# Zero products and masks at the head of a fused attention and expert kernel, one normalisation moved to ScalarE, local scores over two banks

## What was changed

1. TensorE begins with 14 matmuls of zeros (the cleared array kz) into a PSUM bank that is not yet in use, as soon as kz is cleared; four more follow the first two transposes and two more the product of the latent weights.
2. GpSimd writes the band mask right after the other masks, in the prologue, and clears the arrays of the second sequence (kz, v) behind that, once the scaled projection weights of the first stage are written (s_pe_ at 4), where it cleared them once the first half batch was normalised.
3. The second half batch (qh 1) is normalised by ScalarE, x * rs + shift, four activations of 128 x 128; VectorE computes the shift (one small instruction) instead of the four normalising instructions.
4. The scores of a local block are one step: two mask products of 32 rows by 512 columns, one in each bank, on different rows of TensorE, and then the four products of keys and queries; one exponential of ScalarE reads both banks. Before, each half block had its own two mask products of 128 rows by 256 columns, each followed by a product of keys and queries, and its own exponential. GpSimd copies the 32 x 32 diagonal block of far across (three copies) before the ninth global unit's end, so that 32 rows of it can mask 128 keys.

```
--- before.py
+++ after.py
@@ -199,8 +199,8 @@
     for r in range(NPAIRS):
         b, i = divmod(r, NPAIRS // B)
         at = (FIRST_LOCAL, SECOND_LOCAL)[b] + i * PAIR_HALVES
-        beside[at] += [("S", 2 * r, half) for half in range(2)] + [("E", 2 * r + i, half) for i in range(2) for half in range(2)]
-        beside[at + 2] += [("S", 2 * r + 1, half) for half in range(2)]
+        beside[at] += [("S", 2 * r)] + [("E", 2 * r + i) for i in range(2)]
+        beside[at + 2].append(("S", 2 * r + 1))
         beside[at + 5].append(("L", r, "values"))
         beside[at + 8].append(("L", r, "turn"))
         beside[at + 11].append(("L", r, "turn back"))
@@ -375,6 +375,7 @@
         s_link = sem("vector_step")
         s_plink = sem("pool_step")
         s_xn = sem("normed")
+        s_shift = sem("mean_scaled")
         s_xtp = sem("x_transposed")
         s_xts = sem("xT_written")
         s_xh = sem("x_hi_written")
@@ -553,13 +554,23 @@
                 if results_out[0]:
                     pe.wait_ge(s_yd, results_out[0])
 
+            def zero_products(count):
+
+                for _ in range(count):
+                    nc.tensor.matmul(RING[2], kz[:, 0, 0, :], kz[:, 0, 1:5, :], start=True, stop=True)
+
+            pe.wait_ge(s_zero, 1)
+            zero_products(14)
             pe.wait_ge(s_prep, 8 * 16)
             nc.tensor.transpose(SIDE[0:32, 0:128], kvd[:, :], ident).then_inc(s_pw, 1)
             nc.tensor.transpose(SIDE[:, 192:192 + E], rw_in[:, :], ident[0:E, 0:E]).then_inc(s_pw, 1)
 
+            zero_products(4)
+
             def first_weights():
                 pe.wait_ge(s_pe_, 2)
                 nc.tensor.matmul(SIDE[:, 128:192], kvdT[:, :], kvu[:, :], start=True, stop=True).then_inc(s_pw, 1)
+                zero_products(2)
 
             def weights(n):
 
@@ -736,27 +747,27 @@
                 if u - 2 >= 0:
                     pv(u - 2)
 
-            def local_scores(lt, half):
+            def local_scores(lt):
 
                 b, t = divmod(lt, T)
-                n = 2 * lt + half
-                if n == 0:
+                if lt == 0:
                     pe.wait_ge(s_ex, 2 * NU)
+                    pe.wait_ge(s_band, 7)
                 else:
-                    pe.wait_ge(s_lex, n - 1)
-                if t == 0 and half == 0:
+                    pe.wait_ge(s_lex, lt)
+                if t == 0:
                     pe.wait_ge(s_kz, 16 * KVH * (2 * b + 2))
                     for i in range(T):
                         pe.wait_ge(s_turn[i], 16 * (B + b + 1))
-                if n == 0:
-                    pe.wait_ge(s_band, 4)
-                s = LS[n % 2]
-                band = outside[:, :].rearrange("p (o q) -> p o q", o=1).to_broadcast([128, J, QW])
-                for i in range(2):
-                    nc.tensor.matmul(s[:, i * J * QW:(i + 1) * J * QW], far[:, :], band, start=True, stop=False)
-                    at = t * 128 + (2 * half + i) * WIN
-                    last = nc.tensor.matmul(s[:, i * J * QW:(i + 1) * J * QW], kz[:, b, 4 * t + 2 * half + i, :], qT[:, b, :, at:at + QW],
-                                            start=False, stop=True)
+                for half in range(2):
+                    rows = slice(32 * half, 32 * half + 32)
+                    band = outside[rows, :].rearrange("p (o q) -> p o q", o=1).to_broadcast([32, 2 * J, QW])
+                    nc.tensor.matmul(LS[half], far[rows, :], band, start=True, stop=False, skip_group_check=True)
+                for half in range(2):
+                    for i in range(2):
+                        at = t * 128 + (2 * half + i) * WIN
+                        last = nc.tensor.matmul(LS[half][:, i * J * QW:(i + 1) * J * QW], kz[:, b, 4 * t + 2 * half + i, :], qT[:, b, :, at:at + QW],
+                                                start=False, stop=True, skip_group_check=True)
                 last.then_inc(s_lsc, 1)
 
             def local_pv(r):
@@ -764,7 +775,7 @@
                 b, t0 = divmod(2 * r, T)
                 value_bank_evacuated()
                 values_out[0] = r + 1
-                pe.wait_ge(s_lex, 4 * r + 4)
+                pe.wait_ge(s_lex, 2 * r + 2)
                 if t0 == 0:
                     pe.wait_ge(s_vb[b], 16 * 16)
                 o = [LO[i * LOH:(i + 1) * LOH, :].rearrange("p (j q) -> p j q", q=128) for i in range(2)]
@@ -885,6 +896,11 @@
                 q, h = divmod(qh, 2)
                 b, ph = STAGES[q]
                 banks = q_banks(qh)
+                if k == "norm" and qh == 1:
+                    act.wait_ge(s_shift, 1)
+                    for i in range(HT):
+                        last = nc.scalar.activation(x[:, b, HT + i, :], xs[:, b, HT + i, :], ACT.Identity, scale=rs[:, 1, 0, i:i + 1], bias=mv[:, i, 1:2])
+                    last.then_inc(s_xn, 1)
                 if k == "xT":
                     if qh in BETWEEN:
                         return
@@ -916,16 +932,13 @@
                         nc.scalar.activation(P[:, u % 4, part * 1024:(part + 1) * 1024], PAIR[(2 * u + part) % 3], ACT.Exp,
                                              scale=EXP_SCALE).then_inc(s_ex, 1)
 
-            def local_job(lt, half):
-                b = lt // T
-                if lt == 0 and half == 0:
+            def local_job(lt):
+                if lt == 0:
                     act.wait_ge(s_pv, NU)
-                if lt >= 4 and half == 0:
+                if lt >= 4:
                     act.wait_ge(s_lpv, (lt - 3) // 2 + 1)
-                n = 2 * lt + half
-                act.wait_ge(s_lsc, n + 1)
-                nc.scalar.activation(local_p(lt)[:, 2 * half:2 * half + 2, :, :].rearrange("p a j q -> p (a j q)"), LS[n % 2],
-                                     ACT.Exp, scale=EXP_SCALE).then_inc(s_lex, 1)
+                act.wait_ge(s_lsc, lt + 1)
+                nc.scalar.activation(local_p(lt).rearrange("p a j q -> p (a j q)"), bank(0, 2), ACT.Exp, scale=EXP_SCALE).then_inc(s_lex, 1)
 
             def local_step(r, k):
                 if k == "values":
@@ -1003,10 +1016,13 @@
             key_after_query()
             nc.gpsimd.tensor_scalar(minus[:, :], far[:, :], -1.0 / (WSCALE * FAR), None, ALU.mult).then_inc(s_zero, 1)
 
-            pool.wait_ge(s_xn, 1)
-            nc.gpsimd.memset(kz[:, 1, :, :].bitcast(fp32), 0.0).then_inc(s_zero, 1)
-            link(nc.gpsimd.memset(v[:, 1, :, :, :], 0.0))
-            nc.gpsimd.memset(v[:, 1, :, :, HD:HD + 1], 1.0).then_inc(s_zero, 1)
+            def diagonal_blocks():
+
+                for n, (g, lo, hi) in enumerate(((0, 1, 4), (1, 0, 1), (1, 2, 4))):
+                    rows = slice(32 * g, 32 * g + 32)
+                    nc.gpsimd.tensor_copy(far[rows, 32 * lo:32 * hi].rearrange("p (c k) -> p c k", k=32),
+                                          far[rows, rows].rearrange("p (o k) -> p o k", o=1).to_broadcast([32, hi - lo, 32])).then_inc(s_band, 1)
+                    pool.wait_ge(s_band, 5 + n)
 
             def band_mask():
 
@@ -1019,9 +1035,16 @@
                     nc.gpsimd.tensor_copy(outside[32 * c:32 * c + 32, :], wide[32 * c:32 * c + 32, 32 * c:32 * c + QW]).then_inc(s_band, 1)
                     pool.wait_ge(s_band, c + 1)
 
+            band_mask()
+            pool.wait_ge(s_pe_, 4)
+            nc.gpsimd.memset(kz[:, 1, :, :].bitcast(fp32), 0.0).then_inc(s_zero, 1)
+            link(nc.gpsimd.memset(v[:, 1, :, :, :], 0.0))
+            nc.gpsimd.memset(v[:, 1, :, :, HD:HD + 1], 1.0).then_inc(s_zero, 1)
+
             def global_step(u):
                 if u == BANDED:
-                    band_mask()
+                    pool.wait_ge(s_ex, 2 * u)
+                    diagonal_blocks()
 
             steps = {"G": global_step}
             for kind, *args in SCHEDULE:
@@ -1110,7 +1133,9 @@
                     link(nc.vector.tensor_scalar(rs[:, qh % 2, 3, :], rs[:, qh % 2, 3, :], ROOT * ROOT, ROOT * RMS_EPS, ALU.mult, ALU.add))
                 if k == "std" and ph == "g":
                     rsqrt(rs[:, qh % 2, 0:2, :].rearrange("p a t -> p (a t)"), rs[:, qh % 2, 2:4, :].rearrange("p a t -> p (a t)"), 2 * HT)
-                if k == "norm" and ph == "g":
+                if k == "std" and qh == 1:
+                    nc.vector.scalar_tensor_tensor(mv[:, :, 1], mv[:, :, 0], -1.0, rs[:, 1, 0, :], ALU.mult, ALU.mult).then_inc(s_shift, 1)
+                if k == "norm" and ph == "g" and qh != 1:
                     for i, t in enumerate(ts):
                         last = nc.vector.tensor_scalar(x[:, b, t, :], xs[:, b, t, :], mv[:, i, 0:1], rs[:, qh % 2, 0, i:i + 1],
                                                        ALU.subtract, ALU.mult)
```

## The computation

```
xn = layernorm(x)                                   # (2, 1024, 128)
# branch s: two attentions, 16 query heads and 4 key/value heads of 8 features
s  = xn + global_attn(rmsnorm(xn, n1))              # causal, keys and values through a latent of 32
s  = s  + local_attn(rmsnorm(s, n2))                # each query sees the 32 keys up to itself
# branch g: 8 experts, 4 chosen for each token
logits = xn @ router.T + router_bias
w      = softmax over the top 4 logits
h      = (up + 1) * gate * sigmoid(1.702 * gate)    # gate, up = xn @ gate_up[e] + bias, clipped at 7
g      = silu(sum_e w_e * (h_e @ down[e] + bias_e))
out    = x + s * g
```

## Baseline

| what | before |
|---|---|
| time, median of 3 | 376.44 us (376.31 to 376.52) |
| time of the profiled execution | 376.39 us, span in the trace 374.5 us |
| TensorE busy | 342.2 us (91%) |
| VectorE busy | 297.8 us (80%) |
| ScalarE busy | 242.4 us (65%) |
| GpSimd busy | 11.4 us (3%) |
| chain that ended last | TensorE 65%, ScalarE 14%, VectorE 14% |
| granted TensorE clock | 1.00 in every stretch looked at |
| TensorE's first matmul | at 7.55 us |
| first exponential of the global scores | at 26.84 us |

### One profiled run, no edit

The page is one execution under the profiler, slowest core; times in us unless marked ns, Lnnn a source line. Parts: engine busy times, 40 slices in busy tenths (PEclk is TensorE's granted clock), DMA queues, the critical chain, the costliest instruction groups (busy, mean ns, idle before and its releaser), DMA issues.

```text
span 374.5 us, 6138 instructions
## 1 busy us (share of the span) xinstructions
PE 342.2 (91%) x2181; PEld 156.7 (42%) x2181; DVE 297.8 (80%) x715; ACT 242.4 (65%) x306; POOL 11.4 (3%) x30
## 2 busy tenths in 40 slices
PE   1888899999999999989999899999999999999995
PEld 1653233223223333224455445555445554545552
DVE  5987986787774785886999997799995986859774
ACT  1589998999989999995272453624437263463631
POOL 8400000000000000000000000000000000000000
PEclk9999999999999999999999999999999999999999
DMA  5940170002011032088202251030133510301000
GB/s 146 312 119 6 41 256 3 0 19 54 0 38 35 2 52 37 4 205 103 15 8 112 38 109 53 3 112 1 42 49 70 178 45 3 112 0 30 1 0 28
DMA packets 54429, 22.82 MB, mean 61 GB/s; under 512 B 40128, under 2 KB 50032, under 8 KB 54144
## 3 DMA queue, kind: packets, MB, share of 16 engines
q1 hardware_dynamic: 54400, 22.44, 25.0%
HBM read 13.16 MB, written 1.11 MB: 38 GB/s over the span
## 4 chain that ended last, share of the span: by engine, by line
PE 65%; ACT 14%; DVE 14%; issue 6%; DMA 1%; DVEq 0%; ACTq 0%
PE ps L815 16%; PE ps L689 12%; PE ps L843 11%; ACT P L916 7%; PE ps L676 5%; PE ps L631 3%; PE ps L775 3%; PE ps L704 2%; DVE P L1303 2%; ACT L944 2%; DVE P L1312 2%; PE ps L663 2%; ACT P L944 1%; PE ps L758 1%; PE ps L756 1%
## 5 line engine op out<-in xcount | busy, mean ns | idle before, releaser
L916 ACT ACTIVATE P<-ps 128x1024 f32<-128x1024 f32 x144 | 134.7, 1043 | 7.6 <-PE ps L676 7.4
L944 ACT ACTIVATE P<-ps,gub 128x512 f32<-128x512 f32 x64 | 43.2, 686 | 60.3 <-PE ps L815 59.2
L689 PE MATMUL ps<-P,v 128*32 128x512 f32 x576 | 76.3, 604 | 0.4 <-DVE oT L1273 0.2
L843 PE MATMUL ps<-P,dnT 128*128 128x512 f32 x128 | 65.5, 595 | 0.0
L1303 DVE TENSOR_SCALAR P<-ps,gub 128x512 f32<-128x512 f32 x64 | 47.7, 746 | 12.1 <-PE ps L815 12.1
L815 PE MATMUL ps<-xh,guh 128*128 128x512 f16 x128 | 48.7, 381 | 6.0 <-ACT P L944 4.4
L1312 DVE SCALAR_TENSOR_TENSOR P<-P,wb 128x512 f32<-128x512 f32 x64 | 43.7, 683 | 6.3 <-ACT P L944 6.1
L815 PE MATMUL ps<-xl,guh 128*128 128x512 f16 x128 | 48.5, 379 | 0.0
L815 PE MATMUL ps<-xh,gul 128*128 128x512 f16 x128 | 48.5, 379 | 0.0
L1315 DVE SCALAR_TENSOR_TENSOR P<-P 128x512 f32<-128x512 f32 x64 | 44.3, 692 | 2.2
L676 PE MATMUL ps<-qkT 32*128 32x512 f16 x288 | 28.5, 383 | 7.2 <-ACT P L916 7.1
(11 more groups left out here) (157 smaller groups left out, 414.8 us busy)
## 6 DMA issues: line engine op xcount, KB each, us to landing
wb<-combine_rows SPq DMA_DIRECT2D x8, 1024.0 KB, 5.9
P<-_L_ffn_gate_up_proj_dram SPq DMA_DIRECT2D x4, 512.0 KB, 6.6
vb<-kz SPq DMA_DIRECT2D x2, 1024.0 KB, 5.6
xs<-in_L_attn_hidden_dram SPq DMA_DIRECT2D x4, 256.0 KB, 3.9
P<-in_L_ffn_down_proj_dram SPq DMA_DIRECT2D x1, 1024.0 KB
qkT<-stk SPq DMA_TRANSPOSE x32, 2.5
kz<-qkT SPq DMA_DIRECT2D x16, 32.0 KB, 2.0
vb<-v SPq DMA_DIRECT2D x32, 9.0 KB, 1.9
```

Of the source, the lines that this page charges most:

```text
L689: last = nc.tensor.matmul(OB[32 * c:32 * c + 32, :], v[:, b, kt, c, :], P[:, u % 4, c * 512:(c + 1) * 512], start=first, stop=u in ENDS)
L843: nc.tensor.matmul(Y, dnT[:, r, :], up[:, m % 4, :], start=False, stop=r == E * IT - 1).then_inc(s_dn, 1)
L916: nc.scalar.activation(P[:, u % 4, part * 1024:(part + 1) * 1024], PAIR[(2 * u + part) % 3], ACT.Exp, scale=EXP_SCALE).then_inc(s_ex, 1)
L944: nc.scalar.activation(act_in[:, n % 4, :], RING[(2 * n) % 3], ACT.Silu, scale=ALPHA / ACC, bias=gub[:, e, i:i + 1]).then_inc(s_gs, 1)
```

## Forecast, written ahead of the run

It took a chain of small steps to bound the first 27 us and a nearly always busy TensorE the local scores; +0.4 +0.3 +0.2 = +0.9 us, or -0.4 us in the other reading, gave 376.9 us, range 375.2 to 378.0.

## On the chip

Slower: a run takes 1.3% more time than it did.

The changed kernel takes 381.75 us (median; 380.31 to 381.94) against 376.45 us: 1.0134 times the time before, 95% interval 1.0117 to 1.0151. It is 5.3 us slower; 376.9 us was predicted, with 378.0 us as the upper end. The profiled execution took 381.66 us, with a span of 379.9 us.

The account below looks back on a forecast made before the run.

Parts of the forecast that it names:

- the prologue at +0.7 us: First 27 us: projection evacuated 0.4 us later, plus 0.3 us for the normalisation moved to ScalarE.
- the local scores at +0.2 us: Eight feed-forward groups: TensorE time saved by narrow masks does not count, since each group ends waiting for ScalarE; +0.2 us.
- the reading that it leaned to: Whole kernel: large memsets hold VectorE's small prologue steps, evacuation 0.4 us later; sum +0.4 +0.3 +0.2 = +0.9 us.
- a second reading of -0.4 us: Whole kernel: small steps not held by memsets, evacuation 0.9 us earlier; with TensorE savings partly counting, 375.2 us.
- I count 0.0 to +0.3 us per group, +0.2 us in all.: Local scores: one exponential waits for all four products, the second block for the whole first exponential; +0.2 us in all.
- a gain of 0.2 us per block, 3.4 us in all: Local scores: masks of 32 rows, two at a time, save TensorE an estimated 0.2 us per block, 3.4 us in all.
- the projection would be done sooner: Prologue: products in about 1.5 us, query-weight scaling about 0.3 us; projection ends near 11.4 instead of 13.8 us.
- read 0.4 us later: Prologue: VectorE evacuates the projection 0.4 us later, as a small step beside a 1.8 us memset waits over a microsecond.
- Its other term: Prologue: normalisation on ScalarE, estimated 1.0 us, mostly fits its 1.01 us wait before the first exponential; costs 0.3 us.

## Looking back

### Why the prediction was wrong

The prediction had the prologue at +0.7 us and the local scores at +0.2 us in the reading that it leaned to, +0.9 us or 377.3 us; its 376.9 us lies between that and a second reading of -0.4 us. The prologue measured +1.0 us, the local scores +4.2 us: with only the prologue changed the kernel took 377.51 us, with everything 381.75 us, against 376.5 us.

**The main cause is the one exponential that reads a block's two banks.** It stands on a chain through ScalarE: scores of the second block, exponential, table load (1.28 us), SiLU, and TensorE waits at its end for the bank that the SiLU frees. Before, the first half's exponential began while TensorE still made the second half's scores. One over both banks begins only behind all four products: 1.34 us after the last expert product where it was 0.91 us, so a group took 7.89 us where it took 7.52 us. With masks of 128 rows as before, and only the exponential over two banks, the kernel took 381.3 us, all of the loss; with two exponentials and the narrow masks it took 379.2 us, 2.5 us less than the changed kernel, of which about 1.3 us is a fall of the clock that then did not come. The two losses do not add up: the narrow masks with two exponentials still cost 1.7 us over the prologue, and behind the one exponential they cost nothing more.

**The step that failed: "I count 0.0 to +0.3 us per group, +0.2 us in all."** The prediction named the right mechanism, that the exponential waits for all four products and ends at a TensorE that waits for ScalarE, but mis-sized it: eight groups at its own 0.0 to 0.3 us would be up to 2.4 us, and it entered 0.2 us without a reason. It also counted a gain of 0.2 us per block, 3.4 us in all, for TensorE from the shorter masks. That gain does not exist. From the expert product ahead of a block to the one behind it there were 1.09 us before and 1.08 us after: the pair of masks runs side by side, but about 0.1 us is lost where 128-row products give way to 32-row ones and 0.1 us where they come back. So the whole delay stayed: 0.35 us in a group, 0.73 us in the first and the fifth, where the second block also waits for the first one's whole exponential (TensorE stood 0.30 us for it); what the first lost was regained before the second.

The Trainium skill says in "TensorEngine Tiling (Array Packing)", Key Properties, that "Changing tiling mode (not just tile) drains the TensorE"; the trace agrees in that such a gap of 0.1 us stands on either side of the pair. With two exponentials and narrow masks the first exponential starts 1.12 us after the last expert product, 0.2 us later than before, with both masks and both gaps ahead of the first product; how the 1.7 us left over the prologue's cost divide between the order of the masks and the gaps is not shown.

**What the prediction did not have: the clock.** In the seventh group a result's copy stands behind the second exponential. The longer chain raised TensorE's wait there from 0.64 to 1.01 us, and behind it the granted clock was 0.50 (1.2 of 2.4 GHz) from 334 to 337 us; the fp32 transposes there took 1.06 us where they had taken 0.60 us. With four useless products in that wait the clock stayed at 1.00 and the kernel took 380.45 us: 1.3 us of the 4.2 us. The other 2.9 us are the chain itself. That the wait was needed for the fall is shown by filling it; why the clock fell here is not, since five other waits of 1.02 to 1.03 us for the SiLU, in five other groups of the same execution, brought no fall.

**The prologue: right size, half the reason.** The prediction held that the projection would be done sooner (8 products took 1.59 us where they took 3.01 us; it expected 1.5 us) but read 0.4 us later, since the moved memsets fall on VectorE's small steps. Measured: one step that took 0.33 us took 1.15 us and ended 0.03 us after the memset beside it (12.45 against 12.42 us), and VectorE finished reading the projection when it had before (ScalarE's square, which waits for it, began at 14.58 us and 14.54 us). In the trace with only the prologue changed the step caught the next memset too: it took 1.81 us, ended 0.03 us after that one, and the square began at 15.19 us. The Trainium skill, "SBUF — State Buffer", section "SBUF: two separate sides", calls the port pair that VectorE and GpSimd share "an exclusive lock, not a bandwidth split", which a GpSimd operation, or a VectorE operation in a two-port mode, holds for the whole instruction if it starts first. This step agrees in its end just behind the memset; the trace does not show its mode. With the clearing put behind the reading the step took 0.17 us, and the prologue's loss was gone: 376.2 us instead of 377.5 us, with the projection read 1.3 us sooner. That is the reason with a run behind it: the memsets ate the gain that would have paid for the normalisation.

Its other term was the normalisation on ScalarE, estimated at 1.0 us of which 0.3 us would show. It took 1.65 us. By "ScalarE: Activation LUTs" of the Trainium skill, What ACT_TABLE_LOAD costs, an activation of 128 columns with two operands per partition is an estimated 186 + 2 x 93 + 0.833 x 128 = 479 ns, four of them less three overlaps of 93 ns 1.64 us. The trace's 1.65 us agrees. It sits behind VectorE's shift and ahead of the first exponential, which began at 27.80 us instead of 26.84 us: scores were there by 26.98 us plus their length of 0.40 us, so about 0.4 us of that is the normalisation's. The rest looked like the clock, which fell to 0.50 between 16 and 19.5 us after TensorE had waited 3.3 us for VectorE and ScalarE. Filling that wait with products of zeros did not win it back: the clock stayed at 1.00, and the first exponential began at 27.82 us all the same, because VectorE's shift, ready at 26.2 us, and the 1.65 us behind it set the start.

**What stays open:** the changed local scores on the prologue of before were not run, so that the two parts add up is read from the run of the prologue alone. The changed prologue with the normalisation left on VectorE was not run either, so its own share is read from the trace. And why the clock fell only in the seventh group is not known.

### What to carry to other kernels

Before two short instructions are merged into one, look at who waits for the first of them: a merge that saves busy time on an engine that is 64% busy can lengthen the chain on which the 92% busy engine waits, since it starts only when its last input is there. A saving on products that are packed by rows has to be counted from the product ahead to the product behind, with the change of shape on either side, and not from their own length. And a wait that grows by a few tenths (here 0.37 us) can cost three times as much, if the clock falls behind it. A small step of VectorE can wait out a whole GpSimd memset, or two: move long memsets behind a chain of such steps.

### What was not expected of the hardware

- The granted clock fell to 0.50 for about 3 us after a wait of only 1.0 us in a stretch in which TensorE was otherwise nearly always busy. At the same place it did not fall behind 0.64 us (the kernel before) or 0.86 us (two exponentials), but neither did it behind the five waits of 1.02 to 1.03 us for the SiLU in other groups. In one of four executions of the changed kernel (380.31 us, mean clock 0.995) it very likely did not fall either.
- In the prologue a stretch of about 3.5 us at a clock of 0.50 cost nothing that could be measured (377.51 and 377.44 us), because another engine's chain ended later.
- One step of VectorE on 128 x 4 numbers ended 0.03 us after a GpSimd memset whether it caught one (12.45 and 12.42 us) or two (13.36 and 13.33 us): 1.15 or 1.81 us for what takes 0.17 us alone.
- The profile of the kernel before shows a granted clock of 1.00 from 10 to 14 us, yet the eight projection products took 3.01 us there and 1.59 us behind the zero products: the recorded clock does not show that difference in pace.
- Two masks of 32 rows by 512 columns side by side plus four products took 1.08 us between their neighbours, four masks of 128 rows by 256 columns plus the same four products 1.09 us.
